# Last loop: attended factors weighed as rows in groups of 32 columns with h5 added there, and scores over the context from two fp16 parts a side

### Which function is being tuned?

```python
# feed-forward
h3 = _ln(x, ln3_g, ln3_b)
a, g = jnp.split(h3 @ ff_w1 + ff_b1, 2, axis=-1)
x = a * gelu(g) @ ff_w2 + ff_b2 + x
# second layer: input_features = context, query_feature = x
norm_X = _layernorm(context, norm1_w, norm1_b)
norm_F_L = _layernorm(x, norm2_w, norm2_b)
attended = softmax(norm_F_L @ norm_X.T * 256 ** -0.5) @ norm_X       # scores over 77 tokens
h = gelu(attended @ fc1_w.T + fc1_b)                                 # 4 columns
cross_attended = h @ fc2_w.T + fc2_b
norm_cross = _layernorm(cross_attended, norm3_w, norm3_b)
self_attended = softmax(norm_cross @ norm_cross.T * 256 ** -0.5) @ norm_cross
return norm_F_L + gamma2 * (cross_attended + gamma1 * self_attended)
```

### What does the change do?

The context scores of block p (`scores`) were 8 float32 products of 128x128 by 77 columns; now both sides are cut in a high and a low fp16 part and each is three fp16 products, 24 in all. ScalarE writes the high part of the turned queries, VectorE the low part (`low_z3`, new), GpSimd both parts of the context. The weighing by norm2_w now comes from `z3_wide`, which GpSimd makes earlier in its list, and `turn_z3` turns `z3_wide` instead of `z3`.

The attended factors (`attended`) were 8 float32 products with 8 moving columns that gave tokens as rows. Now the factors are stationary, in four groups of 32 columns (two sequences by two halves), and the probabilities move in 256 columns. `h5`, multiplied by the sum of the probabilities, is added in the same bank by 8 fp16 products with the identity. `turn_h5` and ScalarE's copy of it go; ScalarE and VectorE write the fp16 parts (`high_au`, `low_au`), and the division by the sum moves into `result_of`. In the stage before, the rows `back` are cut and placed by 18 small DMAs instead of two.

```diff
 def scores(p):
+    pe.wait_ge(s["nft_lo_out"], KT * (p + 1))
+    pe.wait_ge(s["nxt_lo_out"], p + 1)
...
-            for k in range(KT):
-                ins = nc.tensor.matmul(scores_ps[:, i, :], nft[:, k, i * P:(i + 1) * P], nxt[:, k, b, :], start=k == 0, stop=k == KT - 1)
+            ins = split_matmul(nc, scores_ps[:, i, :], [(nft_hi[:, k, rows], nft_lo[:, k, rows]) for k in range(KT)],
+                               [(nxt_hi[:, k, b, :], nxt_lo[:, k, b, :]) for k in range(KT)])
...
 def turn_z(t):
-    hold(pe, s["nft_out"], KT * max(t - 2, 0))
+    hold(pe, s["nft_lo_out"], KT * max(t - 2, 0))
...
 def turn_z3(p):
-    pe.wait_ge(s["z3_out"], p + 1)
+    pe.wait_ge(s["z3_wide_out"], p + 1)
...
 def attended(p):
-    for i in range(L):
-        b, tt = i // TT, i % TT
-        for tk in range(TT):
-            ins = nc.tensor.matmul(au_ps[:, i, :], probs4_t[:, b, tk, tt * P:(tt + 1) * P], u6[:, TT * b + tk, :], start=tk == 0, stop=tk == TT - 1)
+    groups = [(slice(64 * b + 32 * part, 64 * b + 32 * part + 32), b, part) for b in range(PB) for part in range(TT)]
+    for rows, b, part in groups:
+        nc.tensor.matmul(au_ps[rows], u6x[:, TT * b + part, :], probs4_t[:, b, part, :], start=True, stop=False)
+    for tt in range(TT):
+        for rows, b, part in groups:
+            ins = nc.tensor.matmul(au_ps[rows, tt * P:(tt + 1) * P], h5x[:, TT * b + tt, part, :], ident16[:], start=False, stop=tt == TT - 1)
     ins.then_inc(s["au_done"], 1)
...
-def turn_h5(p):
-    for i in range(L):
-        ins = nc.tensor.transpose(h5t_ps[:, i, :], h5_stage[:, i].rearrange("p h r -> p (h r)"), ident16[:])
...
 def result(p):
-    ins = nc.tensor.matmul(out4_ps[b][:, tt, :], h5t[:, i, :], back_all[:], start=True, stop=True)
+    ins = nc.tensor.matmul(out4_ps[b][:, tt, :], au_all[:, tt * P:(tt + 1) * P], back_b[:, b, :], start=True, stop=True)
...
-def copy_h5t(p):        # ScalarE, f == 1
-    nc.scalar.activation(h5t[:], h5t_ps, ACT.Copy).then_inc(s["h5t_out"], 1)
+def high_au(p):         # ScalarE, f == 0
+    act.wait_ge(s["au_done"], p + 1)
+    hold(act, s["hidden_out"], min(p + 2, S))
+    nc.scalar.activation(au_hi[:], au_ps, ACT.Copy).then_inc(s["au_hi_out"], 1)
...
+def low_z3(p):          # VectorE, f == 2, behind factors4
+    for k in range(KT):
+        dve.wait_ge(s["nft_hi_out"], KT * p + k + 1)
+        nc.vector.scalar_tensor_tensor(out=nft_lo[:, k], in0=turn_ps[k][:], scalar=nb2[:, k:k + 1], in1=nft_hi[:, k], op0=ALU.add,
+                                       op1=ALU.subtract).then_inc(s["nft_lo_out"], 1)
...
 def factors4(p):
+    nc.vector.tensor_scalar(thrice, u6[:, :, 0:RU].unsqueeze(2).to_broadcast([P, L, 3, RU]), PART, None, ALU.mult).then_inc(s["u6x_out"], 1)
...
-def attended_of(p):     # VectorE, f == 0: three operations of 24 to 48 elements
+def low_au(p):          # VectorE, f == 0
+    dve.wait_ge(s["au_hi_out"], p + 1)
+    nc.vector.scalar_tensor_tensor(out=au_all[:], in0=au_hi[:], scalar=low_rows[:, 0:1], in1=au_ps, op0=ALU.mult,
+                                   op1=ALU.add).then_inc(s["au_all_out"], 1)
...
 def result_of(p):
     for b in range(PB):
-        nc.vector.tensor_tensor(z3_wide[:, p % 4, b], turn_ps[b][:], z3_wide[:, p % 4, b], ALU.add).then_inc(s["result_out"], 1)
+        for tt in range(TT):
+            y = z3_wide[:, p % 4, b, tt * D:(tt + 1) * D]
+            ins = nc.vector.scalar_tensor_tensor(out=y, in0=out4_ps[b][:, tt, :], scalar=inv_total4[:, TT * b + tt:TT * b + tt + 1], in1=y,
+                                                 op0=ALU.mult, op1=ALU.add)
+        ins.then_inc(s["result_out"], 1)
...
 # GpSimd: z3_wide moves ahead of rstd4 and split_factors; new behind them:
+nc.gpsimd.tensor_copy(nxt_hi[:], nxt[:]).then_inc(s["nxt_hi_out"], 1)
+nc.gpsimd.tensor_tensor(nxt_lo[:], nxt[:], nxt_hi[:], ALU.subtract).then_inc(s["nxt_lo_out"], 1)
...
+def share_h5(p):        # GpSimd: h5 times the sum, twice as high part and once as low part
```

More of the change, by code:

```diff
@@ L35 @@
 BASE = 1024.0
+PART = 1.0 / 32.0
 def hold(eng, semaphore, count):
@@ L866, in __init__ @@
         self.b1_wide = sc.sb("b1_wide", [P, HB])
-        self.back_all = sc.sb("back_all", [P, D], F16)
+        self.back_b = sc.sb("back_b", [P, 2, D], F16)
+        self.low_rows = sc.sb("low_rows", [P, 1])
         self.gram = sc.sb("gram", [P, RU, RU])
@@ L877, in __init__ @@
         self.gam = ws.sb("gam", [64, 2, D])
-        self.back = ws.sb("back", [P, D])
+        self.back = ws.sb("back", [64, D])
+        self.back_hi = ws.sb("back_hi", [64, D], F16)
         self.b2_row = ws.sb("b2_row", [R, D])
@@ L888, in __init__, with placements @@
             "x_in0", "x_in1", "x_in2")}
+    def placements(self):
+        R, RU = self.R, self.RU
+        places = []
+        for g in range(4):
+            rows = [(0, self.back_hi[32:32 + RU]), (RU, self.back_lo[32:32 + RU]), (2 * RU, self.back_hi[32:32 + RU]), (3 * RU, self.back_hi[0:R])]
+            if g % 2 == 0:
+                rows.append((3 * RU + R, self.back_lo[0:R]))
+            places += [(self.back_b[32 * g + row:32 * g + row + tile.shape[0], g // 2], tile) for row, tile in rows]
+        return places
     def chunks(self):
@@ L984, in cross_attention @@
         chunks = last.chunks()
+        placements = last.placements()
         COLUMNS = 2 * FF // P
@@ L1026, in background @@
                                      (nw2[:], per_partition(w["norm2_w"])), (nb2[:], per_partition(w["norm2_b"])),
-                                     (last.b1_wide[:], on_all(w["fc1_b"])),
+                                     (last.b1_wide[:], on_all(w["fc1_b"])), (last.low_rows[:], consts["low_rows"]),
                                      (last.f5[0:HB], w["fc2_w"].rearrange("d r -> r d")), (last.f5[HB:R], w["fc2_b"].unsqueeze(0)),
@@ L1040, in background @@
                         sp.dma_start(last.b2_row[HB:R], w["norm2_b"].unsqueeze(0)).then_inc(q["late_in"], 16)
-                    if t == 58:
+                    if 36 <= t < 36 + len(placements):
                         sp.wait_ge(q["back_lo_out"], 1)
-                        sp.dma_start(last.back_all[8:8 + R], last.back_lo[0:R]).then_inc(q["back_placed"], 16)
-                        sp.dma_start(last.back_all[40:40 + RU], last.back_lo[32:32 + RU]).then_inc(q["back_placed"], 16)
+                        sp.dma_start(*placements[t - 36]).then_inc(q["back_placed"], 16)
                     if t == 60:
@@ L1455, in background @@
                         nc.vector.memset(last.back[:], 0.0)
+                        nc.vector.memset(last.back_b[:], 0.0)
                     if t == 5:
@@ L1486, in background @@
                         nc.vector.tensor_tensor(last.back[32:64], last.g_low[32:64], last.gam[32:64, 0], ALU.mult).then_inc(q["set5"], 1)
-                    if t == 29:
+                    if t == 30:
                         dve.wait_ge(q["set5"], 2)
-                        nc.vector.tensor_copy(last.back[64:P], last.back[0:64]).then_inc(q["set5"], 1)
-                    if t == 30:
+                        nc.vector.tensor_copy(last.back_hi[:], last.back[:]).then_inc(q["set5"], 1)
+                    if t == 31:
                         dve.wait_ge(q["set5"], 3)
[L1492 to L1495, removed]
+                        nc.vector.tensor_tensor(last.back_lo[:], last.back[:], last.back_hi[:], ALU.subtract).then_inc(q["back_lo_out"], 1)
                     if t == 52:
@@ L1579, in streamed_layers @@
         ident, ident16, half_power, w2_wide, fc1, b1_wide = last.ident, last.ident16, last.half_power, last.w2_wide, last.fc1, last.b1_wide
-        quad, gram, back_all = last.quad, last.gram, last.back_all
+        quad, gram, back_b, low_rows = last.quad, last.gram, last.back_b, last.low_rows
         moments = sc.sb("moments", [P, L, 6])
@@ L1600, in streamed_layers @@
         z3_wide = sc.sb("z3_wide", [P, 4, PB, TT * D])
-        nft = sc.sb("nft", [P, KT, NT])
+        nft_hi, nft_lo = (sc.sb(n, [P, KT, NT], F16) for n in ("nft_hi", "nft_lo"))
+        nxt_hi, nxt_lo = (sc.sb(n, [P, KT, PB, M], F16) for n in ("nxt_hi", "nxt_lo"))
         nxt = sc.sb("nxt", [P, KT, PB, M])
@@ L1626, in streamed_layers @@
         probs4_t = sc.sb("probs4_t", [P, PB, TT, N])
-        au = sc.sb("au", [P, L, RU])
-        h5_stage = sc.sb("h5_stage", [P, L, 2, 64], F16)
-        h5t = sc.sb("h5t", [P, L, P], F16)
+        part_total4 = sc.sb("part_total4", [P, L])
+        u6x = sc.sb("u6x", [P, L, 32])
+        h5_total = sc.sb("h5_total", [P, L, R])
+        h5x = sc.sb("h5x", [P, L, 2, 32], F16)
+        au_hi = sc.sb("au_hi", [P, N], F16)
+        au_all = sc.sb("au_all", [P, N], F16)
         a_ps = [sc.ps(f"a_ps{i}", [P, NT]) for i in range(2)]
@@ L1729, in turn_z3 @@
                         for i in range(L):
-                            ins = nc.tensor.transpose(turn_ps[k][:, i * P:(i + 1) * P], z3[:, i, k * P:(k + 1) * P], ident[:])
```

(123 more changed lines are left out.)

30 lines of the change are left out of this document (12 added, 18 removed).

### What did one profiled run look like?

The page is one execution under the profiler, slowest core; times in us unless marked ns, Lnnn a source line. Parts: engine busy times, 40 slices in busy tenths (PEclk is TensorE's granted clock), DMA queues, the critical chain, the costliest instruction groups (busy, mean ns, idle before and its releaser), DMA issues. The chain is left out here.

```text
span 3133.2 us, 86263 instructions
## 1 busy us (share of the span) xinstructions
PE 2991.8 (95%) x32716; PEld 2141.1 (68%) x32716; DVE 2398.5 (77%) x4933; ACT 2047.6 (65%) x3749; POOL 1556.2 (50%) x1869
## 2 busy tenths in 40 slices
PE   7999999999999699999999799999999999999996
PEld 4666666666666378888878466666666666666665
DVE  5999999999998578888888666666666666666653
ACT  6888888888888366777766345555555555555553
POOL 6777777777777366676666322222222222222211
PEclk9999999999999699999999899999999999999996
DMA  3111111111110122122212100000000000000000
GB/s 86 36 36 36 36 36 36 36 36 36 36 36 26 59 72 64 56 64 64 61 59 80 44 19 30 24 26 32 32 32 32 32 32 32 32 25 23 18 17 28
DMA packets 91900, 124.99 MB, mean 40 GB/s; under 512 B 31938, under 2 KB 41826, under 8 KB 91106
## 3 DMA queue, kind: packets, MB, share of 16 engines
q1 hardware_dynamic: 91490, 119.49, 11.8%
HBM read 69.12 MB, written 50.33 MB: 38 GB/s over the span
## 5 line engine op out<-in xcount | busy, mean ns | idle before, releaser
L526 ACT ACTIVATE a_e<-a_scores_ps,pre_mul_score 128x1024 f32<-128x1024 f32 x512 | 575.1, 1123 | 142.8 <-PE a_scores_ps L329 142.6
L714 DVE TENSOR_TENSOR a_p<-a_e,a_spread_ps 128x1024 uint8<-128x1024 f32 x512 | 597.4, 1208 | 84.9 <-PE a_spread_ps L356 84.9
L792 POOL TENSOR_TENSOR a_folded<-a_e 128x512 f32<-128x512 f32 x384 | 480.5, 1273 | 78.0 <-DVE a_z L702 53.7
L1955 ACT ACTIVATE ff_gate<-ff_g_ps,last_bias_g 128x512 f32<-128x512 f32 x256 | 175.6, 686 | 428.0 <-PE ff_g_ps L140 423.5
L2014 DVE SCALAR_TENSOR_TENSOR ff_u<-ff_a_ps,last_bias_a,ff_gate 128x512 f32<-128x512 f32 x256 | 190.9, 746 | 324.9 <-PE ff_a_ps L140 229.1
L1247 ACT ACTIVATE a_e<-a_scores_ps,pre_mul_score 128x512 f32<-128x512 f32 x320 | 214.6, 691 | 151.1 <-PE a_scores_ps L1119 146.3
L140 PE MATMUL ff_out_ps<-last_w_hi,ff_u_hi 128*128 128x256 f16 x1024 | 279.9, 273 | 0.0
L140 PE MATMUL ff_out_ps<-last_w_lo,ff_u_hi 128*128 128x256 f16 x1024 | 279.8, 273 | 0.0
L140 PE MATMUL ff_out_ps<-last_w_hi,ff_u_lo 128*128 128x256 f16 x1024 | 279.7, 273 | 0.0
L2268 POOL TENSOR_TENSOR ff_rstd<-ff_var_eps,last_half_power 128x4 f32<-128x4 f32 x32 | 32.3, 1008 | 446.3 <-DVE ff_var_eps L2000 425.9
L1382 DVE TENSOR_TENSOR a_p<-a_e,a_spread_ps 128x512 uint8<-128x512 f32 x320 | 213.6, 686 | 30.8 <-PE a_spread_ps L1168 30.5
(11 more groups left out here) (314 smaller groups left out, 8520.3 us busy)
## 6 DMA issues: line engine op xcount, KB each, us to landing
a_xs<-x_dram SPq DMA_DIRECT2D x64, 256.0 KB, 2.8
x<-a_y SPq DMA_DIRECT2D x64, 256.0 KB, 2.8
a_x_ring<-x SPq DMA_DIRECT2D x64, 256.0 KB, 2.7
x<-a_x_ring SPq DMA_DIRECT2D x64, 256.0 KB, 2.8
last_x<-x SPq DMA_DIRECT2D x32, 512.0 KB, 3.7
out_dram<-ff_z_wide SPq DMA_DIRECT2D x32, 512.0 KB, 2.8
a_ctx<-ctx_turned_dram SPq DMA_DIRECT2D x64, 77.0 KB, 2.6
ff_ctx<-ctx_dram SPq DMA_DIRECT2D x32, 154.0 KB
```

The lines of the kernel that those rows point to most:

```text
L526: nc.scalar.activation(e[:, j % 2, u], scores_ps, ACT.Exp, scale=score_mul[:, 0:1]).then_inc(s["exp_out"], 1)
L714: nc.vector.tensor_tensor(p_bytes[u], e[:, j % 2, u], spread_ps[u % 2][:].unsqueeze(2).to_broadcast([P, HU, TT, N]), ALU.mult).then_inc(s[ ...
L792: nc.gpsimd.tensor_tensor(folded[:, u], e[:, j % 2, u, :, 0], e[:, j % 2, u, :, 1], ALU.add).then_inc(s["fold_out"], 1)
L1955: nc.scalar.activation(gate[:, f % 2], g_ps[f % 2][:], ACT.Gelu, bias=bias_g[:, f:f + 1], scale=1.0 / (SZ * SW)).then_inc(s["gate_out"], 1)
```

### What were the times without the change?

| what | value |
|---|---|
| median of three runs | 3138.12 us (3135.3 to 3143.12) |
| profiled execution, its own time | 3134.96 us |
| span of the profile | 3133.2 us |
| PE, DVE, ACT, POOL busy | 95%, 77%, 65%, 50% |
| mean granted clock | 0.978 |
| last loop | from about 1775 us to the end |

### What was predicted before the run?

The prediction took TensorE to bound the last loop: 2.3 us a step saved, less 0.2 for waits, leaves 2.1 in about 30 full steps, 63 us; less 3 us in fill and drain, 3138 - 60 = 3078 us, range 3062 to 3100.

### What happened to the run time?

Change in run time: -1.5%.

The changed kernel takes 3089.28 us (median of four, 3087.44 to 3093.79) against 3137.94 us before, now the median of four as well: a ratio of 0.9853 with a 95% interval of 0.9841 to 0.9865, 48.7 us less. The profiled execution has a span of 3088.5 us at a mean granted clock of 0.977, against 3133.2 us and 0.978.

The account below looks back on a forecast made before the run.

Parts of the forecast that it names:

- about 30: Last loop: number of full steps over which 2.1 us a step were to be saved, 63 us in all.
- TensorE bounds the loop, and a saving on it comes off each step: Last loop: TensorE, busy 200 of 200 us, is the bound; time off its list should come off each step.
- The price of the new products, taken from other stages: Last loop, TensorE: scores 0.95 us less, attended factors 1.15 us less, turning h5 0.2 us; 2.3 us a step.
- The loss to waits on VectorE, 0.2 us a step: Last loop: VectorE's new operations, 1.6 us in all, make turning z wait; 0.2 us a step taken off the saving.
- The wait at turn_z: Last loop: turning z now waits for low_z3; VectorE gets 1.6 us of work where 1.52 us were to spare.
- Fill and drain, 3 us lost: Loop's fill and drain: z3_wide, GpSimd's split and low_z3 lengthen the chain, the missing turn shortens it; 3 us lost.
- The other side: Last loop: VectorE and GpSimd hold TensorE by over 2.3 us a step, say 2.6; about 3150 us; slower given 0.04.

### Why was the prediction right, and where one term was too small?

The prediction took TensorE as the bound of the last loop, summed what its list loses, took off 0.2 us a step for VectorE, and came to 3078 us in a range of 3062 to 3100. Measured were 3089.28 us, in the range, the gain 48.7 us where 60 were forecast. The path was right, and one term of the sum, the loss to waits, was too small by 0.6 us a step (0.80 us came back), about 16 us over 27 full steps; that there were 27 of them and not about 30 took another 6 us. The range of 38 us was wide enough for both.

**The main cause.** TensorE does the same work in less time in a loop that it bounds. Context scores as 24 fp16 products take 0.86 us where eight float32 products took 1.84, attended factors in four groups of 32 columns 0.68 us where 1.79 were needed, and turning h5 (0.22 us) is gone: 2.31 us a step, of which 0.80 came back. With the scores alone put back to float32 the step grew by 0.98 us and the ratio to the kernel before went from 0.9853 to 0.9957.

**TensorE bounds the loop, and a saving on it comes off each step.** Right. It was busy for 200 us of 200 before. With the scores put back the step went from 39.53 to 40.51 us, exactly TensorE's difference, and the freed 11 us of VectorE in 200 changed nothing more.

**The price of the new products, taken from other stages.** Right. The prediction read 0.95, 1.15 and 0.2 us off rows of the same shapes elsewhere in the kernel (77 columns of fp16 at 0.03 to 0.04 us each, sums with weights of 32 columns four abreast) and measured were 0.98, 1.11 and 0.22. Reading a product's cost off another stage of the same kernel was good to 0.04 us.

**The loss to waits on VectorE, 0.2 us a step.** This is the step that failed, in size and in place. It was sought in the part f = 3, where low_z3 works against `turn_z`. It came in part f = 2, at `turn_z3`, and the row of turning the context with the wait went from 0.27 to 0.96 us: 0.69 us a step, or 19 us in 27 steps. There TensorE waits for a bank that `result_of` on VectorE must read first, and `result_of` ended 1.85 us later than before, where about 1.15 us could be lost without harm (of the 1.52 us that had lain between it and the turning, 0.22 went with the turning of h5, and 0.15 always lie between the two). The prediction had priced only new operations. It left out that an operation which was moved, z3_wide on GpSimd, would now run beside other work of VectorE: cz (the normalised context) went from 0.73 to 1.68 us and u_lo (the low part of the feed-forward values) from 0.68 to 1.49 us, 1.76 us together. Another 0.37 us are result_of in four operations instead of two; of the sum of 2.1 us about 0.3 fell into time that VectorE had been idle.

The kernel before showed this price already. There z3_wide ran later in the step, beside another u_lo, and nothing waited for that one:

```profile
2413.82 2.50 POOL L2262 TENSOR_TENSOR ff_z_wide<-ff_z,last_w_wide 128x512 f32<-128x512 f32 x2
2415.27 1.60 DVE L2021 SCALAR_TENSOR_TENSOR ff_u_lo<-ff_u,ff_u_hi 128x512 f16<-128x512 f32 x1
```

Four runs bear this out; in them the kernel before took 3131.85 us, in the second 3134.72. With z3_wide at its old place (which leaves the weight norm2_w out of the context scores) the two operations were short again, TensorE had no wait, and the kernel took 3066.84 us (ratio 0.9793, a step of 38.81 us). With only the input of the turning changed, and z3_wide left early, it took 3091.43 us (0.9867 against the changed kernel's 0.9853), so neither that input nor the wait for GpSimd costs anything. With result_of moved ahead of variance4 (about 1 us of small operations) by one exchange of two calls, which leaves nothing out, it took 3068.78 us (0.9802). With result_of in two operations, its division left out, the step fell by 0.37 us to 39.16 us; the time, 3083.08 us (0.9836), is not clear of the changed kernel's.

**The wait at turn_z.** The prediction feared that low_z3 (1.40 us) would not fit in the 1.52 us that VectorE had to spare. It fits: low_z3 ends 0.69 us ahead of turn_z in the changed kernel, and still 0.49 us ahead with z3_wide at its old place, where TensorE is not held up. Only with the two calls exchanged did about 0.17 us of a step appear ahead of turn_z. There cz and u_lo were still long, and variance4 had come behind result_of and so nearer to low_z3. By itself low_z3 cost TensorE nothing.

**Fill and drain, 3 us lost.** This loss did not come. From the loop's first feed-forward product to the first attended factors the kernel took 133.8 us and takes 131.9 (134.1 with the scores in float32), and from the last attended factors of a full step to the end 117.1 and 118.5: together about 0.5 us gained. The loop itself begins at 1770.7 us instead of 1772.5; it begins anywhere from 1767.5 to 1776.2 us in the profiles of the other runs, so the 18 small DMAs in the stage before show no cost.

**The other side** (VectorE and GpSimd hold TensorE at turn_z3 and turn_z by more than 2.3 us a step) was the right kind of loss, and named the right bank, at a third of the size: 0.80 us.

The rule for the collision stands on the page "SBUF — State Buffer" of the Trainium skill, in the section "SBUF: two separate sides": VectorE and GpSimd share one pair of ports, which is locked and not shared. VectorE needs it for an operation with two inputs in SBUF or in a mode that uses two ports, and the one that comes second stands still until the other's instruction is over. This trace agrees for u_lo, which has two inputs in SBUF: it ends at 2384.13 us, 0.55 us after GpSimd's second operation, and takes 0.68 us alone. It agrees in the main for cz: its second operation starts at 2380.70 and ends at 2382.05 us, after 1.35 us instead of 0.40, and the first of GpSimd's two, which started before it, ends at 2381.90 us. That it ended only 0.15 us later, less than the 0.40 us it takes alone, no run explains. It agrees too that the operation with a PSUM input beside the second one was not slowed (0.73 us).

### What carries over to other kernels?

When a change moves an operation from one place of an engine's list to another, price the move as well as the new work: look what runs on VectorE in the time that a GpSimd operation on SBUF will now take, and follow those operations to the next bank that TensorE waits for. The row of such an operation that already runs beside GpSimd (u_lo with 1.60 instead of 0.68 us in the kernel before) gives the price. In a loop that TensorE bounds, small float32 products are the first thing to take off it: three fp16 products in place of each, or few columns in 32-column groups, had 0.47 and 0.38 of their cost here (0.86 of 1.84 us, 0.68 of 1.79 with the adding of h5), and the costs can be read from like shapes in other stages of the trace. After such a saving, compare the new step with the sum of TensorE's starts; a difference of 0.7 us here was one exchange of two calls on VectorE, worth 0.5% of the whole.

### What did the runs show of the hardware?

- Four float32 products with weights of 32 columns and 256 moving columns each, in four groups of columns, take 0.45 us together, against 0.90 us for 16 of 128 columns in an earlier stage: half the columns, half the time. The records of the four groups start within 0.02 us of each other, and the second record of each follows 0.24 us behind the first, so the groups run side by side.
- Fp16 products with weights of 128x128 and only 77 moving columns start 0.036 us apart, over 24 in a row, with other weights two times out of three (24 in 0.86 us).
- An operation of VectorE that meets GpSimd's on SBUF does not slow in proportion: it ends a fixed time behind GpSimd's instruction, cz 0.15 us and u_lo 0.55 us, and that in the kernel before too (2416.87 against 2416.32 us). GpSimd can lose as well: its two operations took 1.36 and 1.71 us in the changed kernel, and 1.27 each in the kernel before.
- The small product ahead of the grouped ones took 0.88 us to the next start instead of 0.81 us. No run tells why.
